# A fused attention and quantized feed-forward layer: where the products with low weight parts stand in TensorE's program

### What does this kernel compute?

```python
xn = _layernorm(x, axis=-1)
x = x + _L0_attn_ref(xn, Wqkv, bqkv, Wo, bo) + _L0_ffn_ref(xn, w_gate, w_up, w_down)

# _L0_ffn_ref(x, w_gate, w_up, w_down); INTER = 2752
xf = x.astype(jnp.float32) / 128.0
gate = jnp.einsum('bsh,ih->bsi', xf, w_gate)
up = jnp.einsum('bsh,ih->bsi', xf, w_up)
inter = jax.nn.silu(gate) * up
inter_q = jnp.trunc(jnp.clip(inter * 128.0, -128.0, 127.0)).astype(jnp.int8)
down = jnp.einsum('bsi,hi->bsh', inter_q.astype(jnp.float32), w_down)
out = jnp.trunc(jnp.clip(down * 128.0, -128.0, 127.0)).astype(jnp.int8)
```

### Which lines change?

The function `by_low_parts` is gone, and each down tile and the half tile have one body. The register is loaded ahead of it, and in each body the products with low parts stand together in one branch for each bank, in front of the bank's last product. The branch of a bank in a down tile holds 21 whole products and a half one; that of the half tile holds eight. `load_flag`, which was there for the gate and up tiles, has moved up.

```diff
@@ -620,40 +620,34 @@
                 pe.wait_ge(wlo_ok, 3 * h + (2 * (QKV + IT) + 3))
                 pe.wait_ge(has_lo_ok, h + (IT + 1))
 
-            def by_low_parts(par, body):
-
+            def load_flag(par):
 
                 pe.reg_load(low_reg, has_lo[0:1, par, 0:1].bitcast(I32))
                 pe.reg_load(low_reg1, has_lo[0:1, par, 1:2].bitcast(I32))
-                pe.reg_alu(low_reg, low_reg, low_reg1, ALU.bitwise_or)
-                with pe.If_eq(low_reg, 0):
-                    body(False)
-                with pe.Else():
-                    body(True)
-
-            def gate_up_job(dst, par, g, c, low):
+                pe.reg_alu(tile_low[par], low_reg, low_reg1, ALU.bitwise_or)
+
+            def half_job(dst, g, c):
                 for k in range(KT):
-                    nc.tensor.matmul(dst, gu_hi[:, par, g, k, :], xn[:, c, 0, k, :], start=(k == 0), stop=False)
-                    if low:
-                        nc.tensor.matmul(dst, gu_lo[:, par, g, k, :], xn[:, c, 0, k, :], start=False, stop=False)
-                    mm = nc.tensor.matmul(dst, gu_hi[:, par, g, k, :], xn[:, c, 1, k, :],
+                    nc.tensor.matmul(dst, gu_hi[:, 0, g, k, :], xn[:, c, 0, k, :], start=(k == 0), stop=False)
+                    if k == KT - 1:
+                        with pe.If_ne(tile_low[0], 0):
+                            for i in range(KT):
+                                nc.tensor.matmul(dst, gu_lo[:, 0, g, i, :], xn[:, c, 0, i, :], start=False, stop=False)
+                    mm = nc.tensor.matmul(dst, gu_hi[:, 0, g, k, :], xn[:, c, 1, k, :],
                                           start=False, stop=(k == KT - 1))
                 return mm
 
-            def half_block(low):
-
-
-                for c in range(B):
-                    if c >= 2:
-                        pe.wait_ge(inter_ok, c - 1)
-                    gate_up_job(ps[:, 2 + c % 2, :], 0, c % 2, c, low).then_inc(gu_ready, 1)
-                    if c == 1:
-                        transpose_probs(B - 1)
-                    if c == 2:
-                        attend(B - 1)
 
             parts_made(0)
-            by_low_parts(0, half_block)
+            load_flag(0)
+            for c in range(B):
+                if c >= 2:
+                    pe.wait_ge(inter_ok, c - 1)
+                half_job(ps[:, 2 + c % 2, :], c % 2, c).then_inc(gu_ready, 1)
+                if c == 1:
+                    transpose_probs(B - 1)
+                if c == 2:
+                    attend(B - 1)
 
 
             def weights(par, g, half, lo=False):
@@ -688,12 +682,6 @@
                         for part in range(2):
                             nc.tensor.matmul(ps[:, bank, :], w[k], x[k][part], start=False, stop=False,
                                              skip_group_check=True)
-
-            def load_flag(par):
-
-                pe.reg_load(low_reg, has_lo[0:1, par, 0:1].bitcast(I32))
-                pe.reg_load(low_reg1, has_lo[0:1, par, 1:2].bitcast(I32))
-                pe.reg_alu(tile_low[par], low_reg, low_reg1, ALU.bitwise_or)
 
             def gate_0(n, p, par):
 
@@ -840,58 +828,66 @@
                     pe.wait_ge(res_ok, B * h + (c + 1 - B))
                     pe.wait_ge(sgn_ok, B * h + (JOBS_B + c + 1 - B))
 
-                def whole_tiles(c, low, order, opens, closes, following=None):
+                def low_products(c):
+
+                    cols = slice(c * CH, (c + 1) * CH)
+                    with pe.If_ne(tile_low[par], 0):
+                        for n in KEPT:
+                            nc.tensor.matmul(ps[:, 2 * c, :], dn_lo[par][:, n - 1, :], act_of(n)[:, cols],
+                                             start=False, stop=False, skip_group_check=True)
+                        r = ROWS[c % 2]
+                        nc.tensor.matmul(ps[:, 2 * c, :], dn_lo[par][r, NI, :], act_q[r, HALF_SLOT, cols],
+                                         start=False, stop=False, skip_group_check=True)
+                        for n in range(4, 20):
+                            nc.tensor.matmul(ps[:, 2 * c, :], dn_lo[par][:, n - 1, :], act_of(n)[:, cols],
+                                             start=False, stop=False, skip_group_check=True)
+
+                def whole_tiles(c, order, opens, closes, following=None):
                     for i, n in enumerate(order):
                         q = act_of(n)[:, c * CH:(c + 1) * CH]
                         if first and n in BACK:
                             pe.wait_ge(back_ok[BACK[n]], 16)
-                        if low:
-                            nc.tensor.matmul(ps[:, 2 * c, :], dn_lo[par][:, n - 1, :], q,
-                                             start=(opens and i == 0), stop=False)
-                        if following is not None and i == len(order) - 1:
-                            down_parts_made(following)
+                        if i == len(order) - 1:
+                            if closes:
+                                low_products(c)
+                            if following is not None:
+                                down_parts_made(following)
                         mm = nc.tensor.matmul(ps[:, 2 * c, :], dn_hi[par][:, n - 1, :], q,
-                                              start=(opens and i == 0 and not low),
-                                              stop=(closes and i == len(order) - 1))
+                                              start=(opens and i == 0), stop=(closes and i == len(order) - 1))
                     return mm
 
-                def half_tiles(c, w, starts, stops):
+                def half_tiles(c, starts, stops):
                     for e in range(2):
-                        mm = nc.tensor.matmul(ps[:, 2 * (c + e), :], w[par][ROWS[e], NI, :],
+                        mm = nc.tensor.matmul(ps[:, 2 * (c + e), :], dn_hi[par][ROWS[e], NI, :],
                                               act_q[ROWS[e], HALF_SLOT, (c + e) * CH:(c + e + 1) * CH],
                                               start=(e == 1 and starts), stop=(e == 0 and stops))
                     return mm
 
-                def first_jobs(low):
+                load_flag(par)
+                if first:
                     for c in range(0, B, 2):
 
                         pe.wait_ge(q_ok, B * NI + (c + 2))
-                        whole_tiles(c, low, ORDERS[0], True, False)
-                        if low:
-                            half_tiles(c, dn_lo, True, False)
-                        half_tiles(c, dn_hi, not low, False)
-                        whole_tiles(c + 1, low, ORDERS[0], False, False)
+                        whole_tiles(c, ORDERS[0], True, False)
+                        half_tiles(c, True, False)
+                        whole_tiles(c + 1, ORDERS[0], False, False)
                         if c == 0:
                             pe.wait_ge(inter_ok, B * NI + B)
                             project(0, par)
                     for c in range(B):
-                        whole_tiles(c, low, ORDERS[1], False, False)
+                        whole_tiles(c, ORDERS[1], False, False)
                     for c in range(B):
-                        whole_tiles(c, low, ORDERS[2], False, True, 1 if c == B - 1 else None).then_inc(dn_ready, 1)
-
-                def jobs(low):
+                        whole_tiles(c, ORDERS[2], False, True, 1 if c == B - 1 else None).then_inc(dn_ready, 1)
+                else:
                     for c in range(0, B, 2):
                         bank_free(c)
-                        whole_tiles(c, low, ALL_TILES, True, False)
+                        whole_tiles(c, ALL_TILES, True, False)
                         bank_free(c + 1)
-                        if low:
-                            half_tiles(c, dn_lo, True, False)
-                        half_tiles(c, dn_hi, not low, True)
+                        low_products(c)
+                        half_tiles(c, True, True)
                         project(c, par).then_inc(dn_ready, 1)
-                        whole_tiles(c + 1, low, ALL_TILES, False, True)
+                        whole_tiles(c + 1, ALL_TILES, False, True)
                         project(c + 1, par, h + 1 if c + 1 == B - 1 and not last else None).then_inc(dn_ready, 1)
-
-                by_low_parts(par, first_jobs if first else jobs)
 
             BACK = {1: 0, 4: 1, 8: 2, 12: 3, 16: 4}
```

### Where does the old version spend its time?

The page is one execution under the profiler, slowest core; times in us unless marked ns, Lnnn a source line. Parts: engine busy times, 40 slices in busy tenths (PEclk is TensorE's granted clock), DMA queues, the critical chain, the costliest instruction groups (busy, mean ns, idle before and its releaser), DMA issues.

```text
span 983.6 us, 14029 instructions
## 1 busy us (share of the span) xinstructions
PE 956.6 (97%) x4696; PEld 460.1 (47%) x4696; DVE 772.9 (79%) x1445; ACT 581.7 (59%) x852; POOL 99.4 (10%) x132
## 2 busy tenths in 40 slices
PE   6999999999999999999999999999999979999997
PEld 5566565644444444444444444444444434444443
DVE  7869676567888888888888888888888679888865
ACT  4543435576666666666666666666666556655542
POOL 0039960000000000000000000000000000000000
PEclk8999999999999999999999999999999989999999
DMA  6120200120111111111111111111131864444421
GB/s 259 50 86 1 86 0 22 43 86 2 66 65 64 64 64 45 61 64 64 64 64 64 64 43 46 61 64 64 64 123 70 340 248 152 151 150 149 149 96 45
DMA packets 18311, 85.15 MB, mean 87 GB/s; under 512 B 2272, under 2 KB 3552, under 8 KB 12512
## 3 DMA queue, kind: packets, MB, share of 16 engines
q1 hardware_dynamic: 18272, 84.62, 23.7%
HBM read 65.21 MB, written 18.35 MB: 85 GB/s over the span
## 4 chain that ended last, share of the span: by engine, by line
PE 81%; DVE 11%; ACT 5%; issue 2%; DMA 1%; DVEq 0%; SPq 0%; ACTq 0%
PE ps L680 42%; PE ps L853 15%; PE ps L828 4%; PE ps L511 2%; PE ps L559 2%; PE ps L515 2%; PE ps L513 2%; PE ps L538 2%; DVE gu_in L1012 2%; ACT gu_w L1508 2%; DVE work L1205 1%; PE ps L524 1%; PE ps L528 1%; PE ps L526 1%; ACT work L1586 1%
## 5 line engine op out<-in xcount | busy, mean ns | idle before, releaser
L680 PE MATMUL ps<-xn,gu_w 128*128 128x512 f16 x1680 | 378.4, 379 | 2.1 <-DVE work L1217 1.6
L680 PEld LDWEIGHTS ps<-xn,gu_w 128*128 128x128 f16 x1680 | 162.9, 98 | 203.8 <-DVE work L1217 10.6
L1586 ACT ACTIVATE work<-work 128x512 f32<-128x512 f32 (+1 forms) x88 | 55.4, 629 | 121.7 <-DVE work L1235 98.8
L1205 DVE SCALAR_TENSOR_TENSOR work<-work 128x512 f16<-128x512 f32 (+1 forms) x120 | 83.1, 692 | 4.1
L680 PE MATMUL ps<-xn,gu_s 128*128 128x512 f16 x336 | 79.4, 379 | 0.0
L680 PE MATMUL ps<-tx,gu_s 128*128 128x512 f16 x336 | 76.1, 379 | 0.4 <-DVE work L1212 0.4
L1198 DVE TENSOR_SCALAR work<-work 128x512 f32<-128x512 f32 (+1 forms) x120 | 50.8, 423 | 28.6 <-ACT work L1586 27.3
L1586 ACT ACTIVATE work<-ps,descale 128x512 f32<-128x512 f32 x32 | 21.9, 685 | 71.3 <-PE ps L828 70.5
L853 PE MATMUL ps<-xn,tx 128*128 128x512 f16 x256 | 61.9, 386 | 0.0
L853 PE MATMUL ps<-xn,gu_in 128*128 128x512 f16 x256 | 60.5, 379 | 0.0
L1513 ACT ACTIVATE gu_w<-gu_in,to_unit_n 128x1024 f16<-128x1024 f32 x42 | 48.2, 1148 | 17.0 <-DVE gu_in L1012 17.0
(11 more groups left out here) (185 smaller groups left out, 1659.9 us busy)
## 6 DMA issues: line engine op xcount, KB each, us to landing
gu_in<-w_gu SPq DMA_DIRECT2D x21, 1024.0 KB, 4.8
down_in<-w_down SPq DMA_DIRECT2D x7, 1408.0 KB, 7.2
spill<-act_q SPq DMA_DIRECT2D x19, 512.0 KB, 2.6
xn<-spill SPq DMA_DIRECT2D x4, 2048.0 KB, 11.4
tx<-x_feat SPq DMA_DIRECT2D x8, 1024.0 KB, 5.6
gu_in<-x_tok SPq DMA_DIRECT2D x8, 512.0 KB, 4.0
gu_w<-x_tok SPq DMA_DIRECT2D x8, 512.0 KB, 6.5
out<-tx SPq DMA_DIRECT2D x16, 256.0 KB, 2.9
```

What stands on the lines that cost most here:

```text
L680: mm = nc.tensor.matmul(ps[:, bank, :], w[k], x[k][part], start=(start and k == 0 and part == 0), stop=(k == HK - 1 and part == 1), skip_g ...
L1205: nc.vector.scalar_tensor_tensor(sgn[r, buf, :], tmp[r], ONES_DOWN, sgn[r, buf, :], ALU.subtract, ALU.mult).then_inc(signed_ok, 1)
L1586: nc.scalar.activation(mag[r, buf, :], src, ACT.Abs, scale=scale).then_inc(mag_ok, 1)
```

### What were the times without the change?

| what | value |
|---|---|
| median of 3 runs | 983.84 us (982.99 to 984.41) |
| profiled execution: its own time | 985.41 us |
| profiled execution: span | 983.6 us |
| mean granted TensorE clock | 0.992 |
| TensorE busy | 956.6 us, 97% |
| VectorE busy | 772.9 us, 79% |
| ScalarE busy | 581.7 us, 59% |
| GpSimd busy | 99.4 us, 10% |

### What happened to the run time?

New time over old: 0.9901, so faster.

| | before | after |
|---|---|---|
| median | 984.12 us (982.99 to 985.22, 4 runs) | 973.64 us (972.92 to 976.35, 4 runs) |
| profiled execution: its own time | 985.41 us | 973.28 us |
| profiled execution: span | 983.6 us | 971.5 us |
| TensorE busy | 956.6 us | 951.8 us |
| 16 KB blocks on the instruction queue q8 | 25 | 21 |

The ratio of the times is 0.9901, with a 95% interval of 0.9885 to 0.9918: the changed kernel is faster by about 9.7 us (the two medians alone differ by 10.5). No product was added or removed; TensorE runs 4696 in both.

A forecast was written before the change was run, and what follows sets the result against it. TensorE was taken to bound the kernel where the change acts. 983.8 - 4.2 (idle) - 1.0 (slow products) + 0.4 (skips) = 979.0 us, put at 979.5 since more idle may stay; range 975.5 to 985.5.

The forecast's parts named there:

- a fetch of instructions after a far jump: Ahead of the second down tile: TensorE's 6.25 us idle is its sequencer's jump over the unused body, DMA engines 93% busy.
- The first wrong step: Ahead of the second down tile: of the 6.25 us idle, 2 us stay and 4.2 us are saved.
- the slow products: Behind that idle: eight products take 3.32 us where 1.89 is full speed; 1.0 us of this is saved.
- 0.4 us for 36 skips: Down tiles and half tile: added skips cost about 10 ns each, sized from a gate and up tile, 0.4 us in all.
- One way to 991.0 us: Down stage: each of 36 skips over 21 products needs a 0.2 us fetch, idle stays; chance of slower 0.16.
- The other, that the gap belongs to entering the loop: Ahead of the second down tile: idle comes from loop entry, nothing changes, 983.8 us; half as likely as the first.

### Why was the prediction wrong in size and right in direction?

The prediction was 979.5 us, with a range of 975.5 to 985.5. The changed kernel took 973.64 us, below that range: it is faster, as forecast, by about twice as much.

**The main cause.** The kernel before had two bodies for each down tile, one with and one without low products, and TensorE left the one it ran by a jump over the other. Between the first and the second down tile (the seam, below) TensorE ran dry at 798.17 us, while 1.4 MB of weights filled the DMA engines. A 16 KB block of instructions moved among them from 800.4 to 801.4 us, and the next product started at 804.42: an idle of 6.25 us. Behind it the clock stood at the lower of its two levels for some products (granted clock 0.55 in 801 to 804 us). The changed kernel has no such jump left at the ends of its tiles. With one jump of that length, over 182 products that never run, put back into the changed kernel at that place, it took 982.62 us, 0.9976 of the kernel before, where without it the ratio was 0.9901 (973.64 us). The same jump ahead of the last tile, where no weights are loaded, cost nothing: 973.75 us.

**The cause was read rightly.** The prediction took the 6.25 us, which the profile puts down to "issue", for a fetch of instructions after a far jump in busy DMA engines. The jump alone, put back, brought 5.36 us of idle. With the load of weights behind one store besides, it was 2.63 us. So the traffic makes 2.7 us of this idle; the other 2.63 came with the DMA engines 8 to 21% busy (794 to 798 us), and what sets them is open.

**The first wrong step: "I expect 2 us of the gap to stay, 4.2 to be saved, and 1.0 of the slow products."** Nothing stayed; the 2 us came from no row. In the changed kernel, whose code runs on in order, a block moved at 788.2 us and the next at 799.95, with TensorE at work through both, and the whole 6.25 us went. The slow products were mis-sized too. The eight that took 3.32 us instead of 1.89 show 1.4 us already, and those around them were slow as well: from the tile's first down product to its first attention product it took 804.42 to 811.20 us before and 795.10 to 800.05 after, so 1.8 us went and not 1.0. The idle and this make 8.1 us where the prediction had 5.2.

**The second: a term that was left out.** TensorE had a second idle stretch of 1.46 us, at the loop's first jump back, put down in the profile to a ScalarE instruction. A block of instructions moved inside it, from 855.2 us. With one body in tiles 2 to 8 alone this idle was gone, and the kernel 0.26% faster, of which 1.0 us was a shorter idle ahead of the second tile. It was gone also with one body in the first tile alone. The changed kernel has 0.49 us between the loop's tiles in its place, a gain of 1.0 us.

**The third: 0.4 us for 36 skips.** They cost nothing that the trace shows: a bank's 21 products take 4.53 us with a skip among them as without. The prediction's 10 ns for each were the difference of two long stretches, not seen at any skip. The Trainium skill, in "Advanced Engine Details and Errata", section "Control Flow Timing", gives about 108 ns for a compare-and-branch. Such a time would have to be spent by the sequencer while products stand queued: between the products no run here shows it.

The three gains, 6.25 + 1.8 + 1.0 = 9.1 us, are what the traces account for, and the ratio of the times gives 9.7 us with an interval of 8.1 to 11.3. The two profiled executions are 12.1 us apart in span; 2.9 of that come from the first 50 us, where TensorE's clock stood at its lower level for a while in the one before (granted clock 0.89 and 1.00 in the first 25 us), as it did in one execution of the changed kernel with a jump added (0.84).

**What the prediction did not see at all** is that the far jumps stood in a row, each able to take the loss of the one before. With only the first tile's jump removed the kernel took 983.03 us, a ratio of 0.9998: 6.57 us of idle appeared at the second tile's jump, which before came 8 us later, behind the load, and cost nothing. With all jumps kept and the weights' load moved later, the first idle shrank to 2.64 us, 4.25 appeared ahead of the third tile, and the time was 985.27 us. The change pays because it takes away all of them at once: one body in the first tile alone gave 0.02%, which is nothing within its interval, one body in the other down tiles alone 0.26%, the whole change 0.99%.

**The rivals.** One way to 991.0 us was that each of 36 skips needs a fetch, at an estimated 0.2 us that came from no row. It is refuted: a bank's products still take 4.53 us, and the changed kernel moves 21 blocks of instructions where the kernel before moved 25. The other, that the gap belongs to entering the loop, is refuted as well: the changed kernel enters the same loop without idle. Whether the entry adds to the wait once a block has to be fetched is open.

**What stays open.** How much earlier than TensorE its sequencer reads the jump was not measured by itself, nor why the jump at the seam costs 2.63 us with little traffic and none ahead of the last tile, nor how short a jump has to be to cost nothing; only 22 products (nothing) and 182 products were run.

### What carries over to other kernels?

An engine's idle time ahead of its first instruction after a large branch, put down to "issue" or to some event long past, is a candidate for a fetch of code: look if a packet of the instruction queue moves in it, and how full the DMA engines are just before. Put rarely used work in short branches inside one body, not in a twin of the whole body, above all where bulk loads start at the same moment as the jump. And remove such jumps together: one alone may only hand its stall to the next.

### What did the runs show of the hardware?

- TensorE's instructions come in blocks of 16 KB on queue q8 (0.41 MB in 25 packets). The count follows TensorE's program alone: 25 before, 21 after, 23 with a far jump over 182 products added, 23 with one body in tiles 2 to 8 only, and 25 with one body in the first tile only or with the load moved. The Trainium skill, in "Runtime: NRT & Kernel Launch", section "Instruction fetch mechanics", has blocks of 16 KiB fetched in sequence, and says that a taken branch to a target outside a window of two such blocks forces a DMA fetch before execution goes on. The traces agree on the size of the blocks and on the fetch at a far jump; on the window they differ, as the last but one point shows.
- A fetch is not served ahead of bulk data. Ahead of the jump at the seam the sequencer waits for the flag of the second tile, which GpSimd writes. In the kernel before, and with the load of weights moved behind the first store:

```profile
795.36 0.36 POOL L406 PARTITION_ALL_REDUCE has_lo<-lo_sum  x1 [10.26 <-ACT down_in L1443]
```
```profile
792.60 0.36 POOL L406 PARTITION_ALL_REDUCE has_lo<-lo_sum  x1 [10.26 <-ACT down_in L1443]
```

- From the end of this instruction to the start of the block it took 4.7 us before (795.7 to 800.4) and 4.1 us in the changed kernel with one far jump (795.25 to 799.4), but 1.1 us in the kernel before with the later load (792.96 to 794.07) and 1.2 in the changed kernel with the far jump and the later load (793.2 to 794.4). The window in which the block moved in the kernel before, and the one after:

```profile
800.00:801.00 1.00, 0.00 (x0) 0.00 (x0) 0.93 (x3) 0.69 (x1) 0.00 (x0) 1.00 0.87 326
801.00:804.00 3.00, 0.00 (x0) 0.00 (x0) 2.86 (x7) 0.69 (x1) 0.00 (x0) 0.55 0.42 155
```

- At the seam the first product came some 3 us after the block's end in all four (3.05, 2.75, 3.0 and 2.97 us). This is no fixed price of a fetch: ahead of the last tile the block ended at 942.6 us and the first product behind the jump started at 943.75, without idle. At the seam the sequencer had just been held up by the flag, and a loop is entered behind the jump; ahead of the last tile it may have read the jump earlier. Which of the two matters was not tried.
- The loop over the down tiles fetches its code once. In the kernel before, with 624 products written in its body (two tiles with twins), seven blocks moved from 800 to 857 us, in its first pass, and none from 857 to 960 us, while its second and third pass ran. The changed kernel moved four from 799.9 to 841 us and none up to 950. So it seems that more than two blocks of code are kept for TensorE.
- A later start of one transfer can make the kernel slower though it shortens the stall that it was meant to shorten: 985.27 us with the later load, ratio 1.0016 (1.0004 to 1.0029).
